# Head sum in a PSUM bank, and the second gate's bias added in place in PSUM, in a gated linear recurrence with a mixture of experts

**Profiler page.** How to read it: one execution, slowest core, us unless ns; L and a number is a source line. 1 busy time by engine, 2 the same in 40 slices (tenths; PEclk the granted TensorE clock), 3 DMA queues, 4 the chain that set the end, 5 groups by cost and what they waited for, 6 DMA issues and landing times.

```text
span 336.9 us, 6148 instructions
## 1 busy us (share of the span) xinstructions
PE 288.6 (86%) x1689; PEld 225.1 (67%) x1689; DVE 228.6 (68%) x634; ACT 188.7 (56%) x428; POOL 211.4 (63%) x248
## 2 busy tenths in 40 slices
PE   0699888769969899699997998878999999999980
PEld 0567655546647677378776777756788899999330
DVE  2988999979799999988998975842554122222052
ACT  2476373137376587264751668694777178778041
POOL 4589999056795488966677635565827625445252
PEclk9999999697999999989999699999999999999996
DMA  6979980000000001000034024025333556773343
GB/s 194 318 266 410 406 314 2 2 0 1 0 2 0 0 19 47 0 2 1 2 93 134 3 81 126 18 87 140 109 106 114 157 157 181 204 189 91 122 158 94
DMA packets 24258, 36.63 MB, mean 109 GB/s; under 512 B 3630, under 2 KB 14226, under 8 KB 24098
## 3 DMA queue, kind: packets, MB, share of 16 engines
q1 hardware_dynamic: 21954, 32.01, 30.5%
q0 software_dynamic: 2272, 4.24, 3.7%
HBM read 22.35 MB, written 14.34 MB: 109 GB/s over the span
## 4 chain that ended last, share of the span: by engine, by line
PE 47%; DVE 19%; issue 12%; POOL 7%; ACT 6%; DMA 6%; SPq 1%; DVEq 0%; ACTq 0%; POOLq 0%
PE ps L899 9%; PE ps L918 7%; DVE acc L1129 6%; PE ps L738 5%; POOL x_rows L647 4%; PE ps L679 4%; PE ps L862 3%; PE ps L800 3%; PE ps L680 3%; PE ps L681 3%; DVE st_h L1235 2%; DMA xs<-x_rows 2%; DVE o_t L1217 2%; PE ps L734 2%; PE ps L685 2%
## 5 line engine op out<-in xcount | busy, mean ns | idle before, releaser
L656 POOL DMA_INDIRECT y_rows<-b_y,xs x39 | 38.7, 993 | 31.9 <-ACT b_y L1097 27.9
L1089 ACT ACTIVATE b_g<-ps,par 128x128 f32<-128x128 f32 x156 | 44.5, 369 | 15.1 <-PE ps L899 15.1
L599 POOL TENSOR_TENSOR o_t<-o_t,grow 128x512 f32<-128x512 f32 x32 | 43.6, 1372 | 8.4 <-DVE o_t L1123 8.4
L1129 DVE SCALAR_TENSOR_TENSOR acc<-o_t,rs_h,acc 128x128 f32<-128x128 f32 x128 | 47.9, 435 | 0.8 <-DVE acc L1129 0.5
L1123 DVE TENSOR_TENSOR b_yb<-ps,bdn 128x128 f32<-128x128 f32 x39 | 11.3, 291 | 49.5 <-PE ps L918 49.3
L1217 DVE TENSOR_TENSOR_SCAN o_t<-a_t,b_t 128x512 f32<-128x512 f32 x32 | 42.8, 1348 | 2.2 <-ACT b_t L1016 1.8
L918 PE MATMUL ps<-e_dn,b_g 128*128 x312 | 41.6, 277 | 0.7 <-ACT bx L954 0.7
L899 PE MATMUL ps<-bx,w_raw 128*128 128x128 f32 x312 | 41.9, 277 | 0.1
L738 PE MATMUL ps<-w_nat,o_t 128*128 128x128 f32 x256 | 39.0, 298 | 2.0 <-DVE o_t L1217 1.9
L918 PEld LDWEIGHTS ps<-e_dn,b_g 128*128 128x128 f32 x312 | 38.4, 192 | 1.8 <-issue 1.6
L738 PEld LDWEIGHTS ps<-w_nat,o_t 128*128 128x128 f32 x256 | 32.6, 199 | 10.2 <-issue 6.7
(11 more groups left out here) (247 smaller groups left out, 554.7 us busy)
## 6 DMA issues: line engine op xcount, KB each, us to landing
w_raw<-weights SPq DMA_DIRECT2D x45, 256.0 KB, 3.3
x_rows<-blank SPq DMA_DIRECT2D x16, 520.0 KB, 7.3
xs<-x_rows SPq DMA_DIRECT2D x39, 65.0 KB, 2.0
e_dn<-native SPq DMA_DIRECT2D x1, 2048.0 KB, 11.6
o_t<-y_rows SPq DMA_DIRECT2D x4, 512.0 KB, 5.2
x_all<-emb SPq DMA_DIRECT2D x4, 256.0 KB, 7.5
out<-o_t SPq DMA_DIRECT2D x4, 256.0 KB, 2.3
w_nat<-native SPq DMA_DIRECT2D x1, 640.0 KB, 4.0
```

Source lines behind the costliest of these rows:

```text
L599: nc.gpsimd.tensor_tensor(out=tokens(gains[:, i % HG, :]), in0=tokens(outs[:, i % HO, :]), in1=grow[:, h:h + 1, :].to_broadcast([P, T, P]) ...
L656: nc.gpsimd.indirect_dma_start(out=y_rows, out_offset=bass.IndirectOffsetOnAxis(ap=xs[:, s % XS, E:E + 1].bitcast(u32), axis=0), in_=b_y[: ...
L1089: nc.scalar.activation(b_g[:, s % 2, tile(j)], u_bank(s)[:, tile(j)], ACT.Gelu_apprx_tanh, bias=par[:, bass.ds(e * F + (FC_B + F + j), 1)] ...
L1129: return nc.vector.scalar_tensor_tensor(out=dst, in0=a, scalar=s, in1=b, op0=op0, op1=op1)
```

**Starting point.**

- median of three runs: 338.61 us (335.89 to 338.7)
- the profiled execution's own time: 338.83 us
- its span in the trace: 336.9 us
- mean granted TensorE clock: 0.96
- busy: TensorE matmul: 288.6 us, 86%
- busy: VectorE: 228.6 us, 68%
- busy: GpSimd: 211.4 us, 63%
- busy: ScalarE: 188.7 us, 56%
- chain that ended last: TensorE / VectorE / issue: 47% / 19% / 12%

**Computes.**

```python
a  = tanh(einsum('ble,hde->blhd', emb, Wa_w) + Wa_b)     # first gate, 8 heads
bg = einsum('ble,hde->blhd', emb, Wb_w) + Wb_b           # second gate
h_t = a_t * h_(t-1) + bg_t                               # scan over the 512 tokens
Dx = emb @ D_w.T + D_b
out = (einsum('blhd,hkd->blhk', hs, C_w) + C_b) * Dx[:, :, None, :]
out = layernorm(out, hn_g, hn_b)                         # per head
sum_heads = (Dx + einsum('h,blhd->bld', head_w, out)) / 8
z = sum_heads @ Wout_w.T + Wout_b
```

**Change tried.** ScalarE now writes the second gate with its bias back into the bank `pb`, and the scan reads it there, so that TensorE's next use of `pb` waits for the scan. The running sum over heads is kept in the bank `pt`: the first head reads Dx from SBUF and the last writes `acc` in SBUF. Head outputs therefore all use `pc`, and the fourth-stage expert slots wait for the last sum. The copy that started `acc` is gone; the factor 1/8 moves from the gains to the activation that reads the total. In `z` and `u` one intermediate stays in its bank. The list ORDER is a new one.

```diff
 ORDER = steps_of("""
...
         def o_bank_of(i):
-            return (pc, pt)[i % 2]
+            return pc
...
             def gate_b(c, h):        # TensorE
...
-                    pe.wait_ge(b_sb, c * H + h)
+                    pe.wait_ge(scan, c * H + h)
...
             def head_out(c, h):      # TensorE
...
-                if h == 1:
-                    pe.wait_ge(acc_sb, c + 1)
+                if h == 0:
                     pe.wait_ge(dt_sb, c + 1)
-                wait(pe, o_sb, i - 1)
+                wait(pe, o_sb, i)
...
             def b_down(s):           # TensorE
...
-                    pe.wait_ge(o_sb, B * H)
+                    pe.wait_ge(accd, B * H)
...
             def dx_turn(c):          # ScalarE
...
-                copy(dx[:, c % 2, :], pt[:, :]).then_inc(dt_sb, 1)
-                wait(act, st_mm, c - 1)
-                nc.scalar.activation(acc[:, c % 2, :], pt[:, :], ACT.Copy, scale=1.0 / H).then_inc(acc_sb, 1)
+                if c > 1:
+                    act.wait_ge(accd, (c - 2) * H + 1)
+                copy(dx[:, c % 2, :], pc[:, :]).then_inc(dt_sb, 1)
...
             def gate_b(c, h):        # ScalarE
                 act.wait_ge(b_mm, c * H + h + 1)
-                nc.scalar.activation(b_t[:, h % 2, :], pb[:, :], ACT.Identity, bias=col(WB_B + h)).then_inc(b_sb, 1)
+                nc.scalar.activation(pb[:, :], pb[:, :], ACT.Identity, bias=col(WB_B + h)).then_inc(b_sb, 1)
...
             def gate_b(c, h):        # VectorE
...
-                nc.vector.tensor_tensor_scan(out=states[:, i % HS, :], data0=a_t[:, h % 2, :], data1=b_t[:, h % 2, :],
+                nc.vector.tensor_tensor_scan(out=states[:, i % HS, :], data0=a_t[:, h % 2, :], data1=pb[:, :],
                                              initial=0.0, op0=ALU.mult, op1=ALU.add).then_inc(scan, 1)
...
             def scale(c, h):         # VectorE
...
-                if h == 0:
-                    dve.wait_ge(acc_sb, c + 1)
-                else:
-                    dve.wait_ge(accd, i)
-                for t in range(T):
-                    ins = v_stt(acc[:, c % 2, tile(t)], gains[:, i % HG, tile(t)], rs_h[:, t, h:h + 1],
-                                acc[:, c % 2, tile(t)], ALU.mult, ALU.add)
+                wait(dve, accd, i)
+                if h == H - 1:
+                    wait(dve, st_mm, c - 1)
+                before = dx[:, c % 2, :] if h == 0 else pt
+                after = acc[:, c % 2, :] if h == H - 1 else pt
+                for t in range(T):
+                    ins = v_stt(after[:, tile(t)], gains[:, i % HG, tile(t)], rs_h[:, t, h:h + 1],
+                                before[:, tile(t)], ALU.mult, ALU.add)
                 ins.then_inc(accd, 1)
```

More of the change, by code:

```diff
@@ L90 @@
 ORDER = steps_of("""
[L91 to L134, removed]
+    x_stats:0 x_norm:0 weights:0 weights:1 weights:2 x_turn:0 head_rows selectors weights:3 gate_a:0:0 gate_b:0:0
+    gain_rows dx:0 weights:4 gate_a:0:1 dx_turn:0 gate_b:0:1 out:0:0 gate_a:0:2 x_stats:1 gate_b:0:2 turn:0:0 out:0:1
@@ new lines @@
+    gate_a:0:3 gate_b:0:3 out:0:2 turn:0:1 gate_a:0:4 turn:0:2 h_var:0:0 gate_b:0:4 gate_a:0:5 out:0:3 turn:0:3
+    gate_b:0:5 bias_sum x_norm:1 out:0:4 gate_a:0:6 gate_b:0:6 bias_thirds out:0:5 gate_a:0:7 turn:0:4 gate_b:0:7
+    out:0:6 turn:0:5 x_turn:1 out:0:7 scale:0:0 h_var:0:1 dx:1 turn:0:6 scale:0:1 turn:0:7 h_var:0:2 gate_a:1:0
+    gate_b:1:0 scale:0:2 dx_turn:1 gate_a:1:1 out:1:0 scale:0:3 gate_b:1:1 scale:0:4 h_pack:0:0 scale:0:5 gate_a:1:2
+    h_var:0:3 gate_b:1:2 h_pack:0:1 scale:0:6 weights:5 out:1:1 scale:0:7 gate_a:1:3 gate_b:1:3 gate_a:1:4 h_turn:0
@@ new lines @@
+    out:1:2 turn:1:0 total:0 gate_b:1:4 weights:6 z:0 u:0 gate_a:1:5 gate_b:1:5 gate_a:1:6 out:1:3 u_turn:0 turn:1:1
+    turn:1:2 turn:1:3 gate_b:1:6 h_var:1:0 out:1:4 x_stats:2 ffn_up:0 gate_a:1:7 scale:1:0 out:1:5 turn:1:4 scale:1:1
+    gate_b:1:7 x_norm:2 turn:1:5 x_stats:3 ffn_down:0 x_turn:2 out:1:6 proj:0 scale:1:2 dx:2 h_var:1:1 out:1:7
+    gate_a:2:0 turn:1:6 turn:1:7 gate_b:2:0 scale:1:3 gate_a:2:1 dx_turn:2 h_var:1:2 h_pack:1:0 gate_b:2:1 out:2:0
+    attention:0 gate_a:2:2 gate_b:2:2 gate_a:2:3 out:2:1 turn:2:0 scale:1:4 x_norm:3 gate_b:2:3 out:2:2 x1_norm:0
@@ new lines @@
+    scale:1:5 h_var:1:3 gate_a:2:4 gate_b:2:4 gate_a:2:5 out:2:3 scale:1:6 h_pack:1:1 x1_turn:0 gate_b:2:5 gate_a:2:6
+    gate_a:2:7 turn:2:1 scale:1:7 gate_b:2:6 route:0 x2_split:0 h_turn:1 gate_b:2:7 turn:2:2 out:2:4 total:1 turn:2:3
+    h_var:2:0 x_turn:3 z:1 out:2:5 u:1 dx:3 rank:0 turn:2:4 turn:2:5 gate_a:3:0 sh_up:0:0 place:0 gate_a:3:1 u_turn:1
+    h_var:2:1 scale:2:0 gate_b:3:0 out:2:6 ffn_up:1 deal:0 turn:2:6 scale:2:1 gate_a:3:2 scale:2:2 scale:2:3
+    gate_b:3:1 h_pack:2:0 out:2:7 ffn_down:1 scale:2:4 gate_a:3:3 dx_turn:3 proj:1 out:3:0 scale:2:5 h_var:2:2
@@ new lines @@
+    gate_b:3:2 sh_up:0:1 sh_up:0:2 turn:2:7 out:3:1 h_var:2:3 attention:1 gate_b:3:3 sh_up:0:3 scale:2:6 h_pack:2:1
+    x1_norm:1 out:3:2 turn:3:0 turn:3:1 sh_down:0 scale:2:7 h_turn:2 turn:3:2 gate_a:3:4 x1_turn:1 out:3:3 route:1
+    x2_split:1 gate_b:3:4 h_var:3:0 total:2 gate_a:3:5 rank:1 sh_up:1:0 place:1 deal:1 gate_a:3:6 sh_up:1:1 slots:0
+    gate_b:3:5 out:3:4 scale:3:0 gate_a:3:7 z:2 sh_up:1:2 sh_up:1:3 turn:3:3 b_load:0 b_load:1 gate_b:3:6 out:3:5
+    turn:3:4 u:2 sh_down:1 b_load:2 turn:3:5 out:3:6 gate_b:3:7 u_turn:2 turn:3:6 b_turn:0 out:3:7 b_load:3 ffn_up:2
@@ new lines @@
+    h_var:3:1 scale:3:1 scale:3:2 turn:3:7 scale:3:3 scale:3:4 scale:3:5 h_var:3:2 h_pack:3:0 b_turn:1 b_up:0
+    ffn_down:2 b_turn:2 b_up:1 b_down:0 b_load:4 h_var:3:3 proj:2 b_turn:3 b_up:2 b_out:0 scale:3:6 b_down:1
+    h_pack:3:1 b_out:1 scale:3:7 attention:2 b_load:5 b_turn:4 h_turn:3 b_up:3 b_down:2 b_load:6 total:3 b_turn:5
+    b_load:7 x1_norm:2 b_up:4 b_down:3 b_out:2 z:3 b_turn:6 x1_turn:2 b_up:5 b_load:8 b_down:4 route:2 x2_split:2
+    b_turn:7 b_up:6 b_out:3 rank:2 u:3 sh_up:2:0 place:2 u_turn:3 deal:2 b_down:5 slots:1 ffn_up:3 b_out:4 b_out:5
@@ new lines @@
+    b_turn:8 b_up:7 ffn_down:3 b_load:9 b_down:6 b_up:8 proj:3 b_down:7 sh_up:2:1 b_out:6 b_down:8 b_load:10
+    attention:3 b_turn:9 b_turn:10 b_up:9 b_out:7 b_load:11 b_turn:11 sh_up:2:2 sh_up:2:3 x1_norm:3 b_out:8 b_up:10
+    b_down:9 x1_turn:3 b_out:9 b_load:12 b_turn:12 b_up:11 b_down:10 b_load:13 route:3 b_load:14 b_turn:13 x2_split:3
+    b_load:15 b_up:12 b_down:11 rank:3 b_out:10 sh_up:3:0 place:3 b_load:16 b_turn:14 deal:3 slots:2 b_up:13 b_down:12
+    b_load:17 sh_down:2 b_turn:15 b_up:14 b_down:13 b_out:11 sh_up:3:1 b_turn:16 b_out:12 b_up:15 b_down:14 b_load:18
@@ new lines @@
+    b_up:16 b_down:15 sh_up:3:2 b_out:13 b_down:16 b_out:14 b_turn:17 sh_up:3:3 b_load:19 b_turn:18 b_up:17 b_turn:19
+    b_up:18 b_load:20 sh_down:3 b_out:15 b_down:17 b_load:21 b_load:22 b_load:23 b_load:24 b_turn:20 b_up:19 b_down:18
+    b_out:16 b_out:17 b_turn:21 b_up:20 b_down:19 b_turn:22 b_out:18 b_out:19 b_load:25 b_load:26 b_up:21 b_down:20
+    b_turn:23 b_up:22 b_down:21 b_turn:24 b_up:23 b_down:22 b_turn:25 b_load:27 b_up:24 b_down:23 b_turn:26 b_up:25
+    b_down:24 b_turn:27 b_up:26 b_load:28 b_out:20 b_down:25 b_out:21 b_turn:28 b_up:27 b_load:29 b_load:30 b_down:26
@@ new lines @@
+    b_turn:29 b_up:28 b_down:27 b_out:22 b_turn:30 b_load:31 b_up:29 b_down:28 b_turn:31 b_up:30 b_out:23 b_out:24
+    b_load:32 b_load:33 b_load:34 b_load:35 b_out:25 b_down:29 b_turn:32 b_up:31 b_down:30 b_out:26 b_out:27 b_load:36
+    b_out:28 b_load:37 b_turn:33 b_up:32 b_down:31 b_turn:34 b_up:33 b_down:32 b_out:29 b_turn:35 b_out:30 b_up:34
+    b_out:31 b_down:33 b_out:32 b_out:33 b_turn:36 b_up:35 b_down:34 b_load:38 b_turn:37 b_up:36 b_out:34 b_down:35
+    b_turn:38 b_up:37 b_down:36 b_up:38 b_out:35 b_down:37 b_down:38 b_out:36 b_out:37 b_out:38 fin_add:0 fin_sum:0
@@ L135 @@
+    fin_add:1 fin_sum:1 fin_shift:0 fin_add:2 fin_sum:2 fin_shift:1 fin_add:3 fin_out:0 fin_sum:3 fin_shift:2
+    fin_out:1 fin_out:2 fin_out:3
 """)
@@ L172, in build @@
         grow = sb("grow", [P, H, P])
-        hw8 = sb("hw8", [P, H])
         cb_hi = sb("cb_hi", [2 * H, P], f32r)
@@ L304, in build @@
             "s_grow", "s_cbm", "s_cb", "dt_mm", "dt_sb", "gained", "accd", "st_mm", "sT_sb"))
-        xh, xt_mm, xt_hi, xt_lo, dx_mm, dx_sb, acc_sb, a_mm, a_sb, b_mm, b_sb, scan, c_mm, o_sb, o_bn = (
-            sem(n) for n in ("xh", "xt_mm", "xt_hi", "xt_lo", "dx_mm", "dx_sb", "acc_sb", "a_mm", "a_sb", "b_mm", "b_sb",
+        xh, xt_mm, xt_hi, xt_lo, dx_mm, dx_sb, a_mm, a_sb, b_mm, b_sb, scan, c_mm, o_sb, o_bn = (
+            sem(n) for n in ("xh", "xt_mm", "xt_hi", "xt_lo", "dx_mm", "dx_sb", "a_mm", "a_sb", "b_mm", "b_sb",
                              "scan", "c_mm", "o_sb", "o_bn"))
@@ L689, in x_turn @@
                 pe.wait_ge(xh, c + 1)
-                wait(pe, b_sb, c * H)
+                wait(pe, scan, c * H)
                 transposes(pb, lambda t: xn[:, t, :]).then_inc(xt_mm, 1)
@@ L721, in dx_turn @@
```

(17 more changed lines are left out.)

**Forecast.** VectorE was taken to set the pace up to about 165 us, with TensorE the next limit. Of about 14 us less for VectorE, perhaps two thirds, 9 to 10 us, would arrive: 329 us, range 320 to 338 us.

**Effect.** Faster: a run takes 2.5% less time than it did.

The changed kernel takes 329.09 us in the median of four runs (328.36 to 329.48), against 337.56 us before (now the median of four runs), a ratio of 0.9746, 95% interval 0.971 to 0.9782. It is faster, by 8.5 us. The profiled execution took 329.35 us, its span in the trace is 327.3 us (336.9 before), and the mean granted TensorE clock is 0.983 (0.96 before).

A forecast was written before the change was run, and what follows sets the result against it.

The forecast's parts named there:

- 14 us: VectorE, 30 to 165 us: operations with one PSUM input expected free of the GpSimd collision, about 14 us less for VectorE.
- two thirds: TensorE, at 25.56 of 30 us, leaves about 4.4 us per 30, so perhaps two thirds, 9 to 10 us, arrive.
- 10.7 of the 14 us on the accumulate: From 30 to 165 us, 92 accumulates cost 36.5 us, where 25.8 were expected without collision: 10.7 us.
- 3.4 on the scan: From 30 to 165 us, 25 scans cost 33.9 us against 30.5 quiet: 3.4 us.
- both fit if the order places them well: Second gate's bank held 3.2 us plus handoffs, head outputs no longer alternating banks: both fit in 5.4 us per head.
- 344 us as the price of stalls: Round trip TensorE, ScalarE, VectorE on one bank stalls queues 0.5 us on most of 32 heads beyond savings: about 344 us.

**Why the prediction was right on the time and wrong on the shares.**

**The main cause.** The kernel became faster because VectorE operations that read two SBUF tensors collide with large GpSimd operations, and the change gave three groups of them a PSUM input: the scans, the accumulates (the running sum over heads) and the multiply-and-add u of the output block. With all three put back in SBUF, in the new order, the kernel took 351.57 us instead of 329.09. With the second gate alone put back, one and the same trace has four accumulates with two SBUF inputs at 3.47 us beside two GpSimd multiplies, and four with one PSUM input at 1.11 us inside two multiplies. "SBUF — State Buffer" of the Trainium skill, section "Who interferes with whom", states that a VectorE instruction with two SBUF inputs contends with a GpSimd instruction that reads SBUF, and that one with at most one, outside the two-port modes, does not; the trace agrees, 3.17 us before against 1.11 us after for four accumulates across two GpSimd operations. That a PSUM operand might be quicker in itself falls: four accumulates beside a quiet GpSimd take 1.12 us with all operands in SBUF, as long as from PSUM.

**The time.** Forecast 329 us from 338.61, a gain of 9 to 10; measured 329.09 against 337.56, a gain of 8.5. VectorE was said to set the pace up to 165 us and to lose 14 us there on accumulates and scans, of which TensorE, the next limit, would let two thirds through. The 14 us are borne out: at the changed kernel's busy time per instruction between 30 and 165 us, the 92 accumulates of the kernel before would take 10.8 us less, and its 25 scans took 3.6 less. Over the whole span VectorE lost 18.1 us, as u and the heads outside that stretch came on top, and 9.6 us of span came through, 53%. That the total fits to a tenth of a microsecond is in part luck: gains that were not in the sum (u, GpSimd, the clock) stood against a share that was set too high and a price of the new banks that was set at nothing.

**The step that failed: which operations carry the gain.** The prediction put 10.7 of the 14 us on the accumulate, 3.4 on the scan, and left out u, although the change moves its input to PSUM too. Over the whole span the accumulates did lose 12.1 us (47.9 to 35.8), the scans 4.0 (42.8 to 38.8) and u 4.6 (8.0 to 3.4). But with one of them put back at a time, the scan's operand cost 10.2 us, u's 7.6 and the accumulate's only 2.7. So busy time on the busiest engine is not worth the same everywhere. Of 6.3 us by which the accumulates stretched, 2.7 arrived; of the scan's operand, 7.9 us more VectorE time became 10.2 us.

**What the prediction did not count: GpSimd is held as well.** It priced only what VectorE loses. With the second gate alone back in SBUF, GpSimd was busy 210.0 us instead of 193.8; with the running sum alone back, 195.1, and with u's input alone, 194.0. So nearly all of the 17.6 us that GpSimd lost in the change goes with the scan. The scan's operand also pushed the first head's accumulates onto GpSimd's multiplies (4.5 to 6.9 us), and TensorE's waits for the scan rose, from 4.7 to 5.5 us ahead of the gates and from 1.3 to 3.4 us ahead of the head outputs. Which of these makes the scan weigh most, no run separates.

**The clock, which the prediction did not mention.** 4.4 of the 9.6 us of span are TensorE busy time on the same matmuls: before, TensorE stood idle for 2.49 us behind stretched accumulates, and the granted clock was 0.53 for the next 6 us; in the changed kernel it was 1.00 from 30 to 200 us. With u's operand in SBUF, runs of one and the same kernel took 333.27 us at a clock of 0.983 and 337.07 at 0.963. How much of the 8.5 us the clock alone would be worth was not isolated.

**The held bank and the single output bank.** The prediction judged that both fit if the order places them well, put them at nothing in its sum, and gave 344 us as the price of stalls. In the new order they fit, at a price: 5.5 us, uncertain by several, lie between two kernels with that order and SBUF operands, one with the old banks and waits (346.1 us) and one with the new ones (351.57 us). In the old order they do not fit: the changed kernel took 363.64 us, with the scan waiting 20.9 us for ScalarE's bias and TensorE 19.2 us for the scan.

**The order as a cause of its own.** It falls: the new list alone made the old kernel slower, 346.1 us against 337.45. It is a condition all the same: the changed kernel took 363.64 us with the old list and 329.09 with the new one.

**What to carry to other kernels.**

Where VectorE and GpSimd both stream tiles, look in the timeline for a VectorE operation that is long only beside GpSimd, and for a small GpSimd operation that is long only beside a VectorE one; giving the VectorE operation one PSUM input freed both here at no cost in its own length, but the bank is then held longer and the order has to be made anew for that, or the waits cost more than the collisions (363.64 us in the old order, 337.56 before the change). Do not price such a change by adding up stretched time: put each operand back alone, since the scan's, which also holds GpSimd and keeps TensorE waiting, cost here nearly four times the accumulate's, whose own stretch was longer (10.2 us against 2.7; 4.3 us of stretch against 6.3). Test a new order with the old structure and the old order with the new structure before giving either the credit.

**What the runs showed of the hardware that was not expected.**

- A PSUM input, and a PSUM output, cost VectorE nothing here: four quiet accumulates took 1.10 to 1.13 us with it and 1.11 to 1.15 us without, a quiet scan 1.19 to 1.23 us either way.
- ScalarE's bias was 26 ns shorter written to PSUM than to SBUF, 662 against 688 ns for 128x512.
- A scan with two SBUF inputs held GpSimd: an operation on 128x12 elements, 0.21 us beside a scan that reads PSUM, took 1.04 us and ended with the scan that it had started in.
- Not every GpSimd operation holds VectorE. In the kernel before, the power function on 128x12 elements ran from 80.52 us for 2.27 us, and a scan with two SBUF inputs that lay wholly inside it took its quiet 1.21 us. The operations seen to stretch accumulates are those on 128x512 elements, and by less those on 3x384 (four accumulates 1.37 us, from 40.91 us in the kernel before).
- A cast of 48 elements per partition with a single SBUF input was held too, 1.14 us beside the multiplies, where the same cast took 0.19 us in a quiet place of the changed kernel.
